# Halved input products in a selective scan, and a reordered covariance stage

### Which function is being tuned?

```python
x = x + L0(gn(x))   # 3x3 window attention, 8 heads
x = x + L1(gn(x))
x = x + L2(gn(x))
x = x + L3(gn(x))   # expert convolutions

# L1
x_var = jnp.var(X.reshape(N, C, -1), axis=-1, ddof=1)
h = x_var @ fc1_w.T
h = (h - h.mean(-1)) / jnp.sqrt(h.var(-1) + 1e-5) * ln_g + ln_b
y = sigmoid(relu(h) @ fc2_w.T)
xin = y / sqrt(x_var.mean()) * X
Sigma = I / m + 1e-5 * jnp.einsum('gdm,gem->gde', xc, xc)   # 4 groups of 16 channels, all images
Sigma_N = Sigma / trace(Sigma)
for _ in range(3):
    P = -0.5 * P + 1.5 * (P @ P @ P @ Sigma_N)
out = w * (P @ x) + (1 - w) * xin

# L2, the scan over 1024 tokens, 16 states for each of 128 rows
def step(h, inp):
    dA = jnp.exp(dt_t[:, :, None] * A)
    h = dA * h + dt_t[:, :, None] * B_t[:, None, :] * u_t[:, :, None]
    y = jnp.einsum('bdn,bn->bd', h, C_t)
    return (h, y)
```

### Which lines change?

Three edits. (1) From state 6 on, the product of B and dt*u is two instructions of 512 columns, each with its own semaphore count from `b_select`; the order on VectorE becomes second half of state n, first half of state n + 1, scan n. (2) In the covariance stage the last Gram product and the outer product go ahead of the rank-two transposes; the elementwise Gram scaling goes ahead of the trace's chain; the hidden layer's mean product goes, since its weights are centred earlier (two VectorE instructions in the attention block, ahead of the weights' masking on ScalarE). (3) Fillers: two more ahead of the covariance sum and one more behind it.

```diff
@@ -489,8 +489,9 @@
                 return S.activation(dst, a, ACT.Copy, scale=K[mask][:, i:i + 1])
             if part == 0:
                 eng.wait_ge(wb_zero, 1)
+                eng.wait_ge(fc1_ready, 1)
                 for i in range(2):
-                    masked(w1[:, i, 0:16], D["fc1"], "mask2", i)
+                    masked(w1[:, i, 0:16], fc1c[:, :], "mask2", i)
                     ins = masked(w2[:, i, :], D["fc2"], "mask2", i)
             elif part == 1:
                 eng.wait_ge(load_rest, 16)
...
@@ -1041,6 +1045,11 @@
                     inverse(1)
                 elif 2 <= i < len(ORDER):
                     inverse(i)
+                if i == 3:
+                    eng.wait_ge(load_b, 16)
+                    dve_link(eng, V.tensor_reduce(fc1s[:, :], D["fc1"], axis=AXX, op=ALU.add))
+                    V.scalar_tensor_tensor(fc1c[:, :], fc1s[:, :].broadcast_to([P, 16]), -1.0 / 16, D["fc1"], ALU.mult,
+                                           ALU.add).then_inc(fc1_ready, 1)
                 if 10 <= i < 10 + PAIRS:
                     eng.wait_ge(x1_pool, 5)
                     stats(0, slice(0, HALF), i - 10)
...
@@ -1194,20 +1200,19 @@
             E.matmul(PS[:, BK_H, 4:8], w1[:, :, :], xvar[:, :], start=True, stop=True)
             E.matmul(PS[:, BK_H, 8:12], K["ones512"], xvar[:, :], start=True, stop=True).then_inc(stat_ps, 1)
             product(eng, 6)
-            eng.wait_ge(h_in, 1)
-            E.matmul(PS[:, BK_H, 0:4], K["avg16"], hs[:, :], start=True, stop=True).then_inc(h_mean, 1)
+            product(eng, 7)
+            eng.wait_ge(fg_ready, 1)
+            E.matmul(PS[:, BK_Y1, 0:PAIRS * C], K["mask16"], fg[:, :, :], start=True, stop=True).then_inc(outer_ps, 1)
+            eng.wait_ge(trace_in, 1)
+            E.matmul(PS[:, BK_GN, 0:1], K["group16"], spread_sum[:, :], start=True, stop=True).then_inc(trace_ps, 1)
             eng.wait_ge(rank_in, 1)
             for k in range(2):
                 ins = E.transpose(PS[0:2 * PAIRS, BK_RANK, k * P:(k + 1) * P], lr[:, k, :, :].rearrange("p a g -> p (a g)"),
                                   K["ident"])
             ins.then_inc(rank_ps, 1)
-            eng.wait_ge(fg_ready, 1)
-            E.matmul(PS[:, BK_Y1, 0:PAIRS * C], K["mask16"], fg[:, :, :], start=True, stop=True).then_inc(outer_ps, 1)
-            eng.wait_ge(trace_in, 1)
-            E.matmul(PS[:, BK_GN, 0:1], K["group16"], spread_sum[:, :], start=True, stop=True).then_inc(trace_ps, 1)
-            product(eng, 7)
             eng.wait_ge(hd2_in, 1)
             E.matmul(PS[:, BK_H, 16:20], K["avg16"], hd2[:, :], start=True, stop=True).then_inc(h_var, 1)
+            keep_warm(2, BK_S)
             eng.wait_ge(rank_ready, 1)
             for b2 in range(2):
                 E.matmul(PS[0:C, BK_Z, 0:C], lrT[:, 0, b2, :], lrT[:, 1, b2, :], start=(b2 == 0), stop=False)
@@ -1215,7 +1220,7 @@
             for g in range(PAIRS):
                 ins = E.matmul(PS[0:C, BK_Z, 0:C], K["fold"][:, 0:C], gram[:, g, :], start=False, stop=(g == PAIRS - 1))
             ins.then_inc(cov_ps, 1)
-            keep_warm(2, BK_GN)
+            keep_warm(3, BK_S)
             eng.wait_ge(hn_in, 1)
             E.matmul(PS[:, BK_H, 32:36], w2[:, :, :], hn[:, :], start=True, stop=True).then_inc(y_ps, 1)
 
@@ -1292,27 +1297,25 @@
                             ga[:, :].unsqueeze(2).broadcast_to([P, PAIRS, C]), ALU.mult).then_inc(fg_ready, 1)
             eng.wait_ge(stat_ps, 2)
             V.tensor_reduce(vmean[:, :], PS[:, BK_H, 8:12], axis=AXX, op=ALU.add).then_inc(vm_ready, 1)
-            V.tensor_copy(hs[:, :], PS[:, BK_H, 4:8]).then_inc(h_in, 1)
-            V.scalar_tensor_tensor(gbs[:, :], ga[:, 0:1], m0[:, 0:1], gb[:, 0:1], ALU.mult, ALU.add).then_inc(gbs_ready, 1)
-            eng.wait_ge(h_mean, 1)
-            dve_link(eng, V.tensor_tensor(hd[:, :], hs[:, :], PS[:, BK_H, 0:4], ALU.subtract))
+            V.tensor_copy(hd[:, :], PS[:, BK_H, 4:8])
+            dve_link(eng, V.scalar_tensor_tensor(gbs[:, :], ga[:, 0:1], m0[:, 0:1], gb[:, 0:1], ALU.mult, ALU.add))
+            eng.sem_inc(gbs_ready, 1)
             V.tensor_tensor(hd2[:, :], hd[:, :], hd[:, :], ALU.mult).then_inc(hd2_in, 1)
             eng.wait_ge(outer_ps, 1)
             dve_link(eng, V.tensor_tensor(outer[:, :, :], PS[:, BK_Y1, 0:PAIRS * C].rearrange("p (g c) -> p g c", g=PAIRS),
                                           ga[:, :].unsqueeze(2).broadcast_to([P, PAIRS, C]), ALU.mult))
-            eng.wait_ge(trace_ps, 1)
-            dve_link(eng, V.tensor_scalar(tr[:, :], PS[:, BK_GN, 0:1], COV_EPS * T, 16.0 / M1, ALU.mult, ALU.add))
-            dve_link(eng, V.reciprocal(rtr[:, :], tr[:, :]))
-            V.tensor_scalar(dps[:, 0:1], rtr[:, :], 1.0 / M1, None, ALU.mult)
-            V.tensor_scalar(dps[:, 1:2], rtr[:, :], 1.5 / M1, -0.5, ALU.mult, ALU.add).then_inc(dps_ready, 1)
-            V.tensor_scalar(rcov[:, :], rtr[:, :], COV_EPS, None, ALU.mult)
-
             eng.wait_ge(gram_done, BLOCKS)
             V.tensor_tensor(gram[:, :, :], PS[:, BK_G, 0:PAIRS * C].rearrange("p (g c) -> p g c", g=PAIRS),
                             outer[:, :, :], ALU.mult).then_inc(gram_ready, 1)
+            eng.wait_ge(trace_ps, 1)
+            dve_link(eng, V.tensor_scalar(tr[:, :], PS[:, BK_GN, 0:1], COV_EPS * T, 16.0 / M1, ALU.mult, ALU.add))
+            V.reciprocal(rtr[:, :], tr[:, :])
             eng.wait_ge(h_rstd, 1)
             dve_link(eng, V.tensor_tensor(hn[:, :], hd[:, :], hr[:, :], ALU.mult))
+            V.tensor_scalar(dps[:, 0:1], rtr[:, :], 1.0 / M1, None, ALU.mult)
+            V.tensor_scalar(dps[:, 1:2], rtr[:, :], 1.5 / M1, -0.5, ALU.mult, ALU.add).then_inc(dps_ready, 1)
             dve_link(eng, V.tensor_scalar(hn[:, :], hn[:, :], lng[:, 0:1], lnb[:, 0:1], ALU.mult, ALU.add))
+            dve_link(eng, V.tensor_scalar(rcov[:, :], rtr[:, :], COV_EPS, None, ALU.mult))
             V.tensor_scalar(hn[:, :], hn[:, :], 0.0, None, ALU.max).then_inc(hn_in, 1)
 
             eng.wait_ge(cov_ps, 1)
...
+        HALVED = 6
...
@@ -1481,7 +1485,10 @@
                 w, a = ((wB[:, n, :, :], u[:, span(h)]) if n < B_DIRECT else
                         (sel[0:PK, n % N8, :], stack[0:PK, B_STACK + n // N8, span(h)]))
                 ins = E.matmul(PS[:, b_bank(n) + h, :], w, a, start=True, stop=True)
-            ins.then_inc(b_full, 1)
+                if n >= HALVED:
+                    ins.then_inc(b_full, 1)
+            if n < HALVED:
+                ins.then_inc(b_full, 1)
 
         def c_select(eng, n):
 
@@ -1721,15 +1728,25 @@
             S.activation(hp[:, :, :, :].rearrange("p h r w -> p h (r w)"), PS[:, 0:2, 0:(PART + 2) * W],
                          ACT.Copy).then_inc(c1_ready, 1)
 
+        def halves_to(n, h):
+
+            return n + 1 if n < HALVED else HALVED + 2 * (n - HALVED) + h + 1
+
         def products(eng, n):
 
             eng.wait_ge(b_full, n + 1)
             V.tensor_tensor(banks(b_bank(n)), dtu[:, :], banks(b_bank(n)), ALU.mult).then_inc(bu_done, 1)
 
+        def half_product(eng, n, h):
+
+            eng.wait_ge(b_full, halves_to(n, h))
+            half = PS[:, b_bank(n) + h, :]
+            V.tensor_tensor(half, dtu[:, span(h)], half, ALU.mult).then_inc(bu_done, 1)
+
         def scan(eng, n):
 
             eng.wait_ge(da_done, n + 2)
-            eng.wait_ge(bu_done, n + 1)
+            eng.wait_ge(bu_done, halves_to(n, 1))
             if n >= RING:
                 eng.wait_ge(hc_done, n - RING + 1)
             V.tensor_tensor_scan(hS[:, n % RING, :], da[:, n % RING, :], banks(b_bank(n)), 0.0,
@@ -1785,7 +1802,12 @@
             V.tensor_tensor_scan(hS[:, 0, span(1)], da[:, 0, span(1)], b0[:, span(1)], hS[:, 0, SPAN - 1:SPAN],
                                  ALU.mult, ALU.add).then_inc(scan_done, 1)
             for n in range(1, NS):
-                products(eng, n)
+                if n < HALVED:
+                    products(eng, n)
+                else:
+                    half_product(eng, n, 1)
+                if HALVED <= n + 1 < NS:
+                    half_product(eng, n + 1, 0)
                 scan(eng, n)
             read_last(eng)
 
```

More of the change, by code:

```diff
@@ L611, in program @@
         zeros = sb0("zeros", [P, HALF], BF16)
+        fc1s = sb0("fc1s", [P, 1])
+        fc1c = sb0("fc1c", [P, 16])
         qs = sb0("qs", [DH, HEADS])
@@ L637, in program @@
         zeroed = sem("zeroed")
+        fc1_ready = sem("fc1_ready")
         pads = sem("pads")
@@ L1091, in program @@
         rscale = sb1("rscale", [P, 1])
-        hs = sb1("hs", [P, PAIRS])
         hd = sb1("hd", [P, PAIRS])
@@ L1123, in program @@
         trace_ps = sem("trace_ps")
-        h_in = sem("h_in")
-        h_mean = sem("h_mean")
         hd2_in = sem("hd2_in")
```

### Where does the old version spend its time?

One profiled execution on the slowest core, in us unless ns is written; L12 is line 12 of the kernel. 1 busy time (PEld: TensorE's weight loads), 2 busy tenths in 40 slices (PEclk: granted clock), 3 DMA queues, 4 the chain that ended last, 5 costly groups with the idle time before them and its releaser, 6 DMA issues. The chain is left out here.

```text
span 188.8 us, 3112 instructions; the slowest of 8 cores (186.2 to 188.8 us)
## 1 busy us (share of the span) xinstructions
PE 166.1 (88%) x1171; PEld 80.2 (42%) x1180; DVE 144.7 (77%) x229; ACT 106.3 (56%) x195; POOL 85.1 (45%) x62
## 2 busy tenths in 40 slices
PE   7679999899999999998999999997567579999891
PEld 2233445122222223787457634554335346446440
DVE  1784899799997999857643299999999999953711
ACT  2000666789466889544057889996655645802230
POOL 1000019999998762000204700899667567500010
PEclk9996999999999999999999999999999999999999
DMA  5993000000000000000030003200000000000002
GB/s 148 285 272 123 3 0 5 0 0 5 0 0 0 3 0 0 3 0 5 0 111 2 5 14 97 56 0 0 0 3 0 0 0 0 0 3 0 0 0 56
DMA packets 2478, 5.67 MB, mean 30 GB/s; under 512 B 416, under 2 KB 672, under 8 KB 2464
## 3 DMA queue, kind: packets, MB, share of 16 engines
q1 hardware_dynamic: 2384, 5.35, 10.1%
q10 hardware_dynamic: 80, 0.13, 0.2%
HBM read 4.43 MB, written 0.26 MB: 25 GB/s over the span
## 5 line engine op out<-in xcount | busy, mean ns | idle before, releaser
L1744 POOL TENSOR_TENSOR hc<-hS,cs 128x1024 f32<-128x1024 f32 x15 | 35.3, 2365 | 20.5 <-ACT cs L1650 10.2
L712 POOL TENSOR_TENSOR uS<-eS,vS 128x1024 f32<-128x1024 f32 x14 | 27.1, 1968 | 26.3 <-DVE uS L1006 26.3
L1735 DVE TENSOR_TENSOR_SCAN hS<-da,PS 128x1024 f32<-128x1024 f32 x15 | 34.3, 2287 | 1.4
L1650 ACT ACTIVATE cs<-PS 128x1024 f32<-128x1024 f32 x15 | 15.4, 1026 | 12.8 <-PE PS L1501 12.6
L1016 DVE TENSOR_TENSOR on<-PS,rden 128x1024 f32<-128x1024 f32 x16 | 19.4, 1213 | 2.1 <-PE PS L938 1.3
L1025 DVE STREAM_TRANSPOSE oT<-on 128x1024 f32<-128x1024 f32 x16 | 19.9, 1246 | 0.6
L1727 DVE TENSOR_TENSOR PS<-dtu,PS 128x1024 f32<-128x1024 f32 x16 | 19.3, 1208 | 0.0
L410 PE MATMUL PS<-sel 128*128 128x512 bf16 x61 | 17.1, 380 | 0.6 <-issue 0.2
L1643 ACT ACTIVATE da<-dt,An 128x1024 f32<-128x1024 f32 x15 | 17.1, 1141 | 0.0
L804 ACT ACTIVATE uS<-uS 64x1024 f32<-64x1024 f32 x16 | 16.4, 1053 | 0.6
L938 PE MATMUL PS<-uS,taps 128*32 128x512 f32 x128 | 15.4, 598 | 1.0 <-POOL uS L712 0.7
(11 more groups left out here) (319 smaller groups left out, 270.2 us busy)
## 6 DMA issues: line engine op xcount, KB each, us to landing
x<-in_x SPq DMA_DIRECT2D x3, 512.0 KB, 6.5
x<-in_x SPq DMA_DIRECT2D x2, 256.0 KB, 7.8
cst<-in_consts SPq DMA_DIRECT2D x1, 512.0 KB, 10.2
rope<-in_rope SPq DMA_DIRECT2D x1, 512.0 KB, 3.6
pb<-in_pack_b SPq DMA_DIRECT2D x1, 414.0 KB, 9.4
taps<-in_band SPq DMA_DIRECT2D x1, 256.0 KB, 9.1
sel<-in_select SPq DMA_DIRECT2D x1, 256.0 KB, 10.2
stack<-xhi SPq DMA_DIRECT2D x4, 64.0 KB, 2.0
```

The lines of the kernel that those rows point to most:

```text
L712: G.tensor_tensor(*weighted(k, hh), ALU.mult).then_inc(u_pool, 1)
L1735: V.tensor_tensor_scan(hS[:, n % RING, :], da[:, n % RING, :], banks(b_bank(n)), 0.0, ALU.mult, ALU.add).then_inc(scan_done, 1)
L1744: G.tensor_tensor(hc[:, n % HC_RING, :], hS[:, n % RING, :], cs[:, n % CS_RING, :], ALU.mult).then_inc(hc_done, 1)
```

### How long did it take before?

| | |
|---|---|
| median of 3 runs | 191.22 us (190.97 to 191.67) |
| profiled execution | 190.8 us |
| span of its slowest core (6) | 188.8 us; all cores 186.2 to 188.8 |
| busy: TensorE | 166.1 us, 88% |
| busy: VectorE | 144.7 us, 77% |
| busy: ScalarE | 106.3 us, 56% |
| busy: GpSimd | 85.1 us, 45% |
| scan, 15 instructions of 1024 columns | 34.3 us, mean 2287 ns |
| products, 16 instructions of 1024 columns | 19.3 us, mean 1208 ns |

### Did it help?

| | before | after |
|---|---|---|
| median time, 20 runs each | 191.19 us (190.04 to 192.63) | 189.47 us (188.48 to 191.15) |
| profiled execution | 190.8 us | 188.97 us |
| span of its slowest core | 188.8 us (core 6) | 187.2 us (core 0) |

The account below looks back on a forecast made before the run. The prediction took VectorE alone to set the pace of the scan from state 5 on. Its sum was 191.22 - 0.9 (scan stage) - 0.15 (covariance stage), about 190.2 us, with a range of 189.7 to 191.1.

Parts of the forecast that it names:

- Scan stage: From product 5 to scan 15: a half product hides each scan's wait, 36.30 to 35.29 us, less 0.1 us for waits.
- The price of a half product: Scan stage, VectorE: a 512-column product out of PSUM takes 0.69 us, 0.60 us with the overlap of 0.09 us.
- a late select: Scan stage: 0.1 us taken off the gain for waits, among them the last state's, queued behind a transposing sum.
- The first select lands just in time: Scan stage: the first select product of a pair should be through in about 0.4 us, just in time for VectorE.
- the way to a slower kernel: Scan stage: first select matmul arrives only with its pair, 0.2 us late; ten states lose 0.1 us each, 192.1 us.
- Covariance stage: TensorE could end 0.4 us earlier, but VectorE's chain through the hidden layer gains little: 0.15 us less.
- Fillers: Covariance stage: the clock is full already, so more fillers give nothing.
- Centring of the weights: Attention stage: costs VectorE about 0.4 us, but it waits 0.36 us per unit for TensorE later: nothing.

### Why the mechanism held and the time fell below the range

The time fell by 1.72 us, to 189.47, where 190.2 was forecast with a range of 189.7 to 191.1. Of the 1.72 us the scan stage gives 1.23. The main cause of the gain is the wait in front of each scan. In the kernel before, a scan stood directly behind the product it needs and could start only 0.09 us after the product's end; in the changed kernel the first half product of the next state stands between, and the scan starts 0.09 us before the end of the instruction ahead of it. That takes 0.13 us off each state, 3.37 us instead of 3.50, and 1.23 us off the stage. With the scan edit alone the scan stage took the same 55.22 us (56.45 before) and the kernel 190.34 us against 191.64. With the halves kept but both of one state ahead of its scan, the 0.09 us came back, a state took 3.56 us and the stage 57.06: the halves by themselves cost 0.06 us a state, their place gives 0.19.

Point by point:

- *Scan stage, forecast 0.9 us, measured 1.23 us.* This is the first step that missed: the mechanism was right, but the term of the sum was too small, in two places. The price of a half product was taken as 0.60 us, from a 512-column product of 0.69 us elsewhere; the two halves took 1.18 us together, start to start, and a state 3.37 us where 3.40 were summed, about 0.25 us in all. And 0.1 us was taken off for a late select; only the last state waited, 0.04 us. With 0.33 us more in this term alone the forecast would have been 189.8 us, still within the range.
- *Time outside the span, not in the sum.* This is the second step that missed: the sum put at nothing whatever lies outside the stages. The execution's time exceeded the span of its slowest core by 2.02 us in the kernel before (mean of 52 executions), by 1.80 us in the changed one (mean of 20, 1.75 to 1.84), by 1.78 to 1.82 us in the other kernels with half products, and by 2.17 us with the covariance and centring edits alone. So the 0.22 us go with the half products, whether or not the scan stage gained by them. What they are the traces don't show; the cause stays open.
- *The first select lands just in time.* Right, and tighter than was said. With the first half made to wait for its state's second select too, which ends 0.22 us later, each of nine states lost 0.21 us and the scan stage went to 57.08 us, longer than before. So the way to a slower kernel that the forecast named is real, 0.2 us a state, but it did not happen, since each select product signals by itself. It would have cost less than was forecast for it: the stage was 0.63 us longer than before, not 1.0.
- *Covariance stage, forecast 0.15 us, measured 0.12 to 0.14 us.* Right, with its reason: TensorE's sum came 0.60 us earlier, VectorE's scaling 0.12 us. With this part of the change alone the stage took 13.33 us (13.46 before) and the kernel 1.0019 times its time before (0.9994 to 1.0044).
- *Fillers, nothing.* Right in the rows: without the three the stage took 13.34 us at the same full clock, in one execution.
- *Centring of the weights, 0.4 us on VectorE, nothing on the time.* The size was wrong, 0.71 us; the waits of VectorE for TensorE later in the stage took up nearly all of it, and the attention stage grew by 0.04 us.
- *The range.* The stages add up to 1.23 + 0.14 - 0.04 = 1.33 us, and with the 0.22 us outside the span to 1.55 us, which is 189.7 us from the 191.22 that the forecast started from: the lower end of the range. The last 0.2 us lie neither in a stage nor outside the span and are put down to scatter, so that the time fell below the range is in this part luck: a second measurement of the same kernel said 1.3 us by the ratio, 0.9932 (0.9906 to 0.9959; medians 190.29 against 191.43 us). The range left 0.5 us below the forecast for a term that is off, for one that was left out and for this scatter; the two terms alone used all of it.

*Scatter.* The time is that of the slowest of eight cores, and each execution has other slow cores. Up to the first normalisation of the attention stage the cores of the changed kernel's profiled execution took 25.4 to 27.6 us, and behind it they agree within 0.13 us. Two things differ there. The first products on the input's statistics start between 11.8 and 13.3 us. And in this loading stage some cores' TensorE is granted half its clock, 1.2 instead of 2.4 GHz, for some 3 us. Core 0 of the changed kernel had it; stretches of 1 us, the column behind POOL is the granted clock:

```profile
core 0: us, PE busy (x) PEld busy (x) DVE busy (x) ACT busy (x) POOL busy (x), PEclk, DMA share, GB/s
...
14.00:15.00 1.00, 0.75 (x21) 0.74 (x24) 0.93 (x5) 0.00 (x0) 0.00 (x0) 0.71 0.91 279
15.00:16.00 1.00, 1.00 (x10) 0.38 (x6) 0.60 (x4) 0.00 (x0) 0.00 (x0) 0.50 0.42 164
16.00:17.00 1.00, 1.00 (x10) 0.32 (x4) 0.00 (x0) 0.00 (x0) 0.00 (x0) 0.50 0.06 20
```

TensorE had idled 1.36 us before, waiting for statistics, and the 32 matmuls behind took 3.73 us; on core 4 of the same execution it had idled 0.24 us and they took 2.04 us. Timeline of TensorE, core 0:

```profile
12.29 0.36 PE L373 MATMUL PS<-mv,cst 128*128 128x8 f32 x2 [1.36 <-DVE mv L433]
...
14.27 3.73 PE L854 MATMUL PS<-x,simWs 128*32 128x64 f32 x32 [0.25 <-DVE simWs L459]
```

and core 4:

```profile
12.71 0.36 PE L373 MATMUL PS<-mv,cst 128*128 128x8 f32 x2 [0.24 <-DVE mv L433]
...
14.69 2.04 PE L854 MATMUL PS<-x,simWs 128*32 128x64 f32 x32 [0.16 <-DVE simWs L459]
```

But the length of this idle stretch does not decide it. On core 0 of the kernel with the scan edit alone TensorE idled longer, 1.44 us, and the same matmuls took 2.04 us at the full clock (granted 1.00 over the span):

```profile
13.34 0.36 PE L373 MATMUL PS<-mv,cst 128*128 128x8 f32 x2 [1.44 <-DVE mv L433]
...
15.31 2.04 PE L850 MATMUL PS<-x,simWs 128*32 128x64 f32 x32 [0.25 <-DVE simWs L459]
```

What decides it is not shown.

Over the change's 20 runs, the 80 cores with a mean clock of 1.000 have a median span of 185.9 us, the 40 with less than 0.994 one of 187.4 us. How many cores have it and how late they started differs from execution to execution, in the kernel before as well, and the change does not touch this stage. It also bears on the two altered kernels that lost the gain, the one with both halves ahead of their scan and the one whose first half waited for both selects: behind the first normalisation both took 161.51 us, 0.52 to 0.53 us more than before, while their times were 0.1 to 0.3 us below before. Of this, 0.23 us are the time outside the span. They also had fewer cores below 0.994, 1.6 and 1.7 per execution where the kernel before had 2.7. That this is the whole of the rest was not tested.

### What carries over to other kernels?

Where one engine is full and its instructions depend on one another in pairs, put an independent instruction between the two: here that was worth 0.19 us each time, and splitting a 1024-column product to get such an instruction cost 0.06. Check what the earlier read asks of the engine that feeds it; with one count for a pair of matmuls instead of one for each, each of nine states lost 0.21 us and the stage more than its gain. When a change is worth less than the scatter of the slowest core, read its size from the stage's rows on every core, which agreed within 0.03 us in the scan and the covariance stage. Then compare the time with the span too, since here 0.22 us changed outside it, and allow for the scatter in the range.

### What did the runs show of the hardware?

- Two VectorE instructions without a dependence overlapped in the scan stage: the next started 0.09 us before the first one's end. A scan that waited for the product directly ahead of it started 0.09 us after that product's end. This second gap is not the same everywhere: in the attention stage a transposition started 0.03 us after the end of the product it reads (38.39 - 37.13 - 1.23, core 0 of the changed kernel). The Trainium skill, "VectorE: DVE Perf Modes", section "Rules for kernel authors", advises to minimise the count of operations and not the semaphores. For this chain the trace disagrees in the main, as 10 more instructions made the stage 1.23 us shorter by keeping the scan off its own producer; it agrees in that the same 10 more, placed so that the wait stayed, made the stage 0.61 us longer.
- A float32 product in place in PSUM took 1.207 us for 1024 columns and 0.680 us for 512, so 0.153 us of it is fixed (2 x 0.680 - 1.207), and of that only 0.06 us showed when two halves ran back to back (1.18 us from the first one's start to the scan's, against 1.12 us from a whole product's start to the instruction behind it). The Trainium skill, "VectorE: DVE Perf Modes", section "The TRN2 errata", gives (N + 151)/0.96 ns for a float32 tensor-tensor addition of N columns, 1.224 and 0.691 us as estimates by that rule. The trace is 1 to 2% below.
- On VectorE a tiny instruction can cost more than it looks: the centring's second one, 16 columns wide with a scalar broadcast to them, took 0.63 to 0.65 us on the eight cores, while its first, which sums 16 columns into one, took 0.11 us. Why is not shown.
